# Four buffers for gathered expert rows, and a reordered start of the first attention batch, in a fused attention and expert kernel

**Profile.** The page is one execution under the profiler, slowest core; times in us unless marked ns, Lnnn a source line. Parts: engine busy times, 40 slices in busy tenths (PEclk is TensorE's granted clock), DMA queues, the critical chain, the costliest instruction groups (busy, mean ns, idle before and its releaser), DMA issues.

```text
span 1533.5 us, 18405 instructions
## 1 busy us (share of the span) xinstructions
PE 1386.5 (90%) x6777; PEld 1121.6 (73%) x6777; DVE 948.0 (62%) x1199; ACT 630.4 (41%) x797; POOL 319.4 (21%) x247
## 2 busy tenths in 40 slices
PE   5889999999999999998997779877788999999998
PEld 4668787777878787876886657755566778888886
DVE  5467777677776867774572646554557664555543
ACT  3354554545455555453210546554556621011100
POOL 1001102020202020103217323334344111111110
PEclk9989999999999999998999889888898999999999
DMA  6967778686878686695645698797886788888884
GB/s 226 272 195 248 218 245 259 206 257 209 251 236 263 218 266 215 209 218 171 196 137 159 191 300 228 201 297 209 246 260 169 250 290 262 240 240 244 259 256 130
DMA packets 216840, 350.59 MB, mean 229 GB/s; under 512 B 26992, under 2 KB 129392, under 8 KB 207088
## 3 DMA queue, kind: packets, MB, share of 16 engines
q1 hardware_dynamic: 198192, 282.31, 61.0%
q0 software_dynamic: 10528, 52.85, 11.4%
q10 hardware_dynamic: 8064, 14.68, 2.8%
HBM read 266.11 MB, written 99.41 MB: 238 GB/s over the span
## 4 chain that ended last, share of the span: by engine, by line
PE 32%; DMA 12%; DVE 4%; ACT 3%; issue 2%; POOL 2%; SPq 1%; ACTq 0%; POOLq 0%; DVEq 0%
PE scores L821 10%; PE scores L822 9%; PE scores L823 9%; DMA b_in<-in_bT_dram,brow_i 6%; DMA res<-x_scratch 4%; ACT b_hl L1029 2%; POOL hs_scratch L1566 1%; PE work L857 1%; DMA w_in<-in_wT_dram 1%; PE work L858 1%; DVE b_hl L1410 1%; DVE a_l L1368 1%; SPq L561 1%; DVE w_l L1361 1%; DMA a_in<-xT_scratch 1%
## 5 line engine op out<-in xcount | busy, mean ns | idle before, releaser
L821 PE MATMUL scores<-w_h,a_h 128*128 128x512 f32 x896 | 359.0, 401 | 60.8 <-DVE a_l L1368 56.6
L822 PE MATMUL scores<-w_l,a_h 128*128 128x512 f32 x896 | 355.1, 396 | 0.0
L823 PE MATMUL scores<-w_h,a_l 128*128 128x512 f32 x896 | 354.8, 396 | 0.0
L821 PEld LDWEIGHTS scores<-w_h,a_h 128*128 128x128 f32 x896 | 171.8, 192 | 103.8 <-DVE a_l L1368 51.3
L1014 ACT ACTIVATE a_h<-a_in 128x512 fp32r<-128x512 f32 x168 | 93.9, 620 | 314.6 <-DMA a_in<-xT_scratch 204.6
L1368 DVE TENSOR_TENSOR a_l<-a_in,a_h 128x512 fp32r<-128x512 f32 x168 | 130.4, 824 | 124.8 <-ACT a_h L1014 120.6
L823 PEld LDWEIGHTS scores<-w_h,a_l 128*128 128x128 f32 x896 | 171.2, 191 | 38.9
L822 PEld LDWEIGHTS scores<-w_l,a_h 128*128 128x128 f32 x896 | 171.8, 192 | 37.6
L691 PE MATMUL scores<-ctxT_h,nT_h 128*112 128x494 f32 (+1 forms) x512 | 175.0, 342 | 10.1 <-DVE ctxT_l L1119 6.7
L1129 DVE TENSOR_TENSOR raw_l<-raw_in,val_h 128x512 fp32r<-128x512 f32 x192 | 154.9, 826 | 45.5 <-ACT val_h L945 45.3
L790 PE MATMUL scores<-val_h,eT_h 128*112 128x512 f32 (+1 forms) x384 | 159.5, 415 | 19.2 <-DVE raw_l L1129 17.5
(11 more groups left out here) (153 smaller groups left out, 1903.6 us busy)
## 6 DMA issues: line engine op xcount, KB each, us to landing
ctxT_in<-in_ctxT_dram SPq DMA_DIRECT2D x64, 750.0 KB, 6.6
a_in<-xT_scratch SPq DMA_DIRECT2D x42, 1024.0 KB, 9.4
raw_in<-in_ctx_dram SPq DMA_DIRECT2D x32, 1280.0 KB
w_in<-in_wT_dram SPq DMA_DIRECT2D x32, 512.0 KB, 11.1
x<-in_x_dram SPq DMA_DIRECT2D x8, 1792.0 KB, 10.6
xT_scratch<-xT_st SPq DMA_DIRECT2D x8, 1792.0 KB, 11.8
res<-x_scratch SPq DMA_DIRECT2D x56, 256.0 KB, 7.9
y_add<-y_scratch SPq DMA_DIRECT2D x56, 256.0 KB, 5.5
```

The source lines that it names most:

```text
L821: pe.matmul(o, ah, wh, start=(k == 0), stop=False)
L822: pe.matmul(o, ah, wl, start=False, stop=False)
L823: last = pe.matmul(o, al, wh, start=False, stop=(k == KD - 1))
```

**Old kernel.**

| what | before |
|---|---|
| median of three runs | 1538.42 us |
| the profiled execution | 1535.22 us, span 1533.5 us |
| busy PE / DVE / ACT / POOL | 1386.5 / 948.0 / 630.4 / 319.4 us |
| bytes moved | 350.59 MB, mean 229 GB/s |
| software DMA queue (gathers and scatters) | 52.85 MB, 11.4% of 16 engines |
| granted TensorE clock, mean | 0.957 |

**Reference program.**

```python
x = x + attention(layernorm(x), ctx)            # softmax(q @ ctx.T) @ ctx, no scaling
h = layernorm(x)
base_out = einsum('bsi,oi->bso', h, base_w) + base_b
res_hidden = einsum('bsi,ri->bsr', h, A)        # R = 64
probs = softmax(einsum('bsi,ei->bse', h, router_w))
topw, topi = top_k(probs, 2)                    # E = 16, weights made to sum to 1
delta = einsum('bse,bsr,eor->bso', combine(topw, topi), res_hidden, B)
x = x + base_out + 0.5 * delta
```

**Modification.** b_in gets four buffers in place of two: it spans 128 partitions, and each slot uses the lower or the upper 64 (halves). The first four gathers are issued together, and later ones run six slots ahead of the scatter, not four. The scatter of the hidden rows moves from tiles 7 to 10 to tiles 6 to 9, the first expert preparation from tile 10 to 11, and the slots are spread as two each on tiles 12 and 13 and three each on tiles 14 to 26 (before: three each on 11 and 12, none on 13 and 14, four on 15, three each on 16 to 26). In the first batch the first two context blocks are split ahead of the transposes' copies, only two of four transpose groups stand in front of the scores, the other two go between the score blocks, and the loads of the values stand earlier in the queue.

```diff
...
     SG = 4
+    BR = 4
     GROUPS = -(-SL // SG)
...
         ends_at = over([at_nT[0] + 4 * E * E], "ends_at", [R, SL, E])
-        b_in = over(at_nT, "b_in", [R, 2, D])
+        b_in = over(at_nT, "b_in", [P, 2, D])
         routes = list(at_nT)
...
-            if stage == "pre" and n >= 2:
-                return scores[:, n - 2, :]
             return work[:, slot_of(stage, name, n), :]
...
         s_bank = scores[:, 0, BANK:2 * BANK]
+
+        def halves(s):
+
+            same, other = slice(0, R), slice(R, P)
+            return (same, other) if s % BR < 2 else (other, same)
...
         yrow_ready = sem("yrow_ready")
-        b_loaded = [sem(f"b_loaded{i}") for i in range(2)]
+        b_loaded = [sem(f"b_loaded{i}") for i in range(BR)]
         b_high = sem("b_high")
...
         HID_TAIL_AT, HN_TAIL_AT = 1, 6
-        HR_AT, ROUTE_AT, COUNT_AT, PLACE_AT, SCATTER_AT = 3, 4, 6, 6, (7, 8, 9, 10)
-        Y_FIRST_AT = 10
-        ROUTING = (ROUTE_AT, ROUTE_AT + 1, PLACE_AT)
+        HR_AT, ROUTE_AT, COUNT_AT, PLACE_AT, SCATTER_AT = 3, 4, 6, 6, (6, 7, 8, 9)
+        Y_FIRST_AT = 11
+        ROUTING = (ROUTE_AT, ROUTE_AT + 1, PLACE_AT, Y_FIRST_AT)
...
         Y_TILES, n = {}, 0
-        for g in (11, 12) + tuple(range(TT + 1, 2 * TT - 1)):
-            count = min(4 if g == TT + 1 else 3, SL - n)
+        for g in range(TT - 2, 2 * TT - 1):
+            count = min(2 if g < TT else 3, SL - n)
             Y_TILES[g] = list(range(n, n + count))
...
         assert n == SL
-        Y_BEHIND = {3: (3, 8, 13), 4: (2, 6, 10, 14)}
+        Y_BEHIND = {2: (4, 11), 3: (3, 8, 13)}
...
                     load_ctxT(b, j)
-                if first:
-                    for c in range(1, CH):
-                        load_raw(0, c)
-                else:
+                    if first and j - LR + 2 < CH:
+                        load_raw(0, j - LR + 2)
+                if not first:
                     raw_again(b - 1, CH - 1)
...
                 load_ctxT(0, j)
+            sp.dma_start(ar_in[:, :, :], arT).then_inc(ar_loaded, 16)
             load_raw(0, 0)
-            sp.dma_start(ar_in[:, :, :], arT).then_inc(ar_loaded, 16)
+            load_raw(0, 1)
             one(0, "first")
...
                         x2T_of(stage, b, b - 1, x2, (X2T_BEFORE.index(j),))
+                    if stage == "first" and j in (1, 2):
+                        first_rows(j + 1)
                     pe.wait_ge(ctx_ready, b * NPC + j + 1)
+                    if stage == "first" and j % 2 == 0:
+                        pe.wait_ge(drained, job_no("pre", 0, "qT", j // 2) + 1)
                     for k in range(CP * j, CP * j + CP):
...
-            pe.wait_ge(ident_ready, 2)
-            for n in range(NX):
+            def first_rows(n):
+
                 for q in range(NQ):
                     pe.wait_ge(ln1_first[q], n + 1)
+                if n >= 2:
+                    take(job_no("pre", 0, "qT", n))
                 transpose_rows("pre", 0, "qT", xn, n)
+
+            pe.wait_ge(ident_ready, 2)
+            first_rows(0)
+            first_rows(1)
             one(0, "first")
...
             def one(b, stage):
-                for j in range(0 if stage == "first" else HR, NPC):
+                for j in range(HR, NPC):
                     ctx_high(b, j)
+                    if stage == "first" and j in (2, 3):
+                        high("pre", 0, "qT", j, four_blocks(nT_h, j), 2, 2 * LQ)
                     if stage != "first" and j in (3, 4):
...
             def expert_high(s):
-                act.wait_ge(b_loaded[s % 2], (s // 2 + 1) * 16)
+                act.wait_ge(b_loaded[s % BR], (s // BR + 1) * 16)
                 at_least(act, y_done, (s - 1) * NC)
-                act.activation(b_hl[0:R, s % 2, :], b_in[:, s % 2, :], ACT.Copy).then_inc(b_high, 1)
+                same, other = halves(s)
+                act.activation(b_hl[same, s % 2, :], b_in[same, s % 2, :], ACT.Copy).then_inc(b_high, 1)
...
-            for n in range(NX):
+            for j in range(HR):
+                ctx_high(0, j)
+            for n in range(2):
                 high("pre", 0, "qT", n, four_blocks(nT_h, n), 2, 2 * LQ)
...
                 if g == Y_FIRST_AT:
-                    slots_high(0)
                     expert_high(0)
                     expert_high(1)
+                    slots_high(0)
                 for s in Y_TILES.get(g, []):
...
                 for j in range(NPC):
-                    if j >= HR or stage == "first":
+                    if j >= HR:
                         ctx_low(b, j)
+                    if stage == "first" and j in (2, 3):
+                        low("pre", 0, "qT", j, four_blocks(nT_h, j), four_blocks(nT_l, j), 2, 2 * LQ)
...
                 dve.wait_ge(b_high, s + 1)
-                dve.tensor_tensor(b_hl[R:P, s % 2, :], b_in[:, s % 2, :], as_f32(b_hl[0:R, s % 2, :]),
+                same, other = halves(s)
+                dve.tensor_tensor(b_hl[other, s % 2, :], b_in[same, s % 2, :], as_f32(b_hl[same, s % 2, :]),
                                   ALU.subtract).then_inc(b_ready, 1)
...
                                   ALU.add).then_inc(ln1_first[0], 1)
-            for n in range(NX):
+            ctx_low(0, 0)
+            for n in range(2):
                 low("pre", 0, "qT", n, four_blocks(nT_h, n), four_blocks(nT_l, n), 2, 2 * LQ)
+            ctx_low(0, 1)
             dve.wait_ge(consts_ready, 1 + E)
...
                 if g == Y_FIRST_AT:
-                    slots_low(0)
                     expert_low(0)
                     expert_low(1)
+                    slots_low(0)
                 for s in Y_TILES.get(g, []):
...
             def load_expert(s):
-                if s >= 2:
-                    pool.wait_ge(b_ready, s - 1)
+                if s >= BR:
+                    pool.wait_ge(b_ready, s - BR + 1)
                 else:
                     pool.wait_ge(route, PLACED)
-                pool.indirect_dma_start(b_in[:, s % 2, :], None, bT.rearrange("e r d -> (e r) d"),
+                same, other = halves(s)
+                pool.indirect_dma_start(b_in[same, s % 2, :], None, bT.rearrange("e r d -> (e r) d"),
                                         bass.IndirectOffsetOnAxis(ap=brow_i[:, s:s + 1], axis=0)
-                                        ).then_inc(b_loaded[s % 2], 16)
+                                        ).then_inc(b_loaded[s % BR], 16)
...
                         pool.wait_ge(fresh_stored, 16)
-                        load_expert(0)
-                        load_expert(1)
+                        for s in range(BR):
+                            load_expert(s)
                     per = -(-2 * TT // len(SCATTER_AT))
...
                 if g == Y_FIRST_AT:
-                    load_expert(2)
-                    load_expert(3)
+                    load_expert(BR)
+                    load_expert(BR + 1)
                 for s in Y_TILES.get(g, []):
                     scatter_out(s)
-                    if s + 4 < SL:
-                        load_expert(s + 4)
+                    if s + BR + 2 < SL:
+                        load_expert(s + BR + 2)
```

**Outcome.** The edit saved 5.0% of the run time.

| | before | after |
|---|---|---|
| median of four runs | 1534.84 us (1529.47 to 1540.98) | 1458.39 us (1453.22 to 1463.9) |
| ratio of the two | | 0.9501, 95% interval 0.9447 to 0.9556 |
| profiled execution | 1535.22 us, span 1533.5 us | 1453.22 us, span 1451.5 us |
| busy PE / DVE / ACT / POOL | 1386.5 / 948.0 / 630.4 / 319.4 us | 1365.1 / 950.6 / 634.3 / 325.4 us |
| bytes moved, mean rate | 350.59 MB, 229 GB/s | 350.59 MB, 242 GB/s |

The kernel became 76 us faster with the same bytes and nearly the same work on every engine; TensorE's own busy time fell by 21 us because its clock was higher. The profiled execution after is the fastest of its four, so the two spans lie 82.0 us apart.

A forecast was written before the change was run, and what follows sets the result against it. The prediction took TensorE to bound the kernel, with the change acting in two stretches where it does not run freely. Its terms, 35 + 15 - 5 + 10 = 55 us, gave 1483 us, range 1452 to 1512 us.

The forecast's parts named there:

- The gather term: Expert-slot tiles: gathers issued two slots sooner cover a landing; 35 us, some 30 from a_l waits, the rest from the clock.
- The fear of the queues: Expert-slot stretch: neither floor (248 us traffic, 243 us matmuls) is reached, since the same bytes in less time land later.
- The schedule term: Second stage: the earlier scatter and later first slot remove TensorE's 15.4 us wait for hs; 15 us gained.
- 5 us given back at tiles 13 and 14: Slots now stand on these tiles, where the next column chunk's weights are loaded and split; 5 us lost.
- The first batch, 10 us: First batch: scores start about 4 us sooner; values and next rows landing sooner give perhaps 6 us.
- The strongest way to a slower kernel: Two more gathers in flight delay activations' and residuals' loads, tile 14 waits for weights; about 1548 us; slower by over 1%: 0.02.

**Why the direction was right and the gain larger than forecast.**

The forecast was 1483 us, a sum of four terms worth 55 us; measured were 1458.39 us, which is inside the stated range of 1452 to 1512 us but near its lower end, and 76 us.

**The main cause.** GpSimd issues its work in program order, and on every tile the bias add of a coming tile stood ahead of the scatters and gathers of expert rows. In the kernel before it waited 82 us in ten pieces of up to 11.6 us for those tiles' residuals, so gathers left late; ScalarE then waited up to 12.6 us for one, with the next tile's activations and the copies of results to y_out behind it, and TensorE up to 10.6 us for the activations. A lead of six slots instead of four covers the lateness, and the third and fourth buffer are there only so that the lead can be longer. Four kernels show it, all with the new schedule and the new first batch: four buffers and a lead of six took 1458.39 us; four buffers and a lead of four 1507.91 us; two buffers and a lead of four 1508.66 us; two buffers, a lead of four and the bias add behind the gathers 1465.09 us. In the changed kernel GpSimd stands at the residuals longer than before (100 us in ten pieces), and it costs TensorE no wait for activations. The Trainium skill, page "PSUM — Partial Sum Buffer", section "Engine vs sequencer instructions", says that the queues of ScalarE, VectorE and GpSimd are strict FIFO; the trace agrees, with a gather issued 1.5 us behind the end of a bias add that had waited 8.9 us.

**The gather term, 35 us, was too small.** The prediction said that two slots more of lead cover a landing, that 30 of the 48.3 us of TensorE's waits for a_l (the low part of a tile's activations) go, and some 5 us of clock. In the changed kernel no wait for a_l is left between the routing and the last slot, and the clock there went from 0.88 to 0.96, which took 15.0 us off TensorE's busy time. The lead and buffers alone, on the old kernel, brought 36.6 us, as the term had it; taken out of the changed kernel they cost 50.3 us. It also put the lateness on the landing (5 to 12.9 us), where the issue behind the residual cost most: with two buffers, moving the bias add alone won back 43.6 of 50.3 us while the landing stayed (8.6 and 9.2 us in the median).

**The fear of the queues was too large.** The prediction held the gain down because the same bytes in less time land later. They did: the median gather went from 8.0 to 10.4 us. But the lead hides it, and the DMA share could rise from 0.76 to 0.90 in the stretch.

**The schedule term, 15 us for the wait for the hidden rows (hs) less 5 us given back at tiles 13 and 14, was right in both halves; what the sum missed is that schedule and gathers help each other.** The wait for hs went from 15.4 to 1.6 us, and the new wait for weights at tile 14 is there, 5.3 us. With two buffers the new schedule gave what was forecast: the kernel with everything but the four buffers and the longer lead gained 23 us, of which 13 were the first batch's. With four it gave more: the kernel with the four buffers and the longer lead alone took 1495.26 us, 36.9 us above the changed kernel; less 13 us for the first batch, 24 us are left. In that kernel TensorE waited 21.2 us for hs, not 15.4, and 10.3 us for weights, not 3.8: tiles that no longer wait for gathers arrive sooner at what the old schedule has not ready. In the kernel with two buffers and the new schedule, the wait for weights at tile 14 was 13.8 us, not 5.3, because late gathers stood ahead of ScalarE's copies of them. So gathers and schedule are worth about 63 us together and 36.6 and 10 us one by one, and most of the 21 us by which the sum fell short lies here. The size is rough: it is a difference of medians, and kernels with the same code from tile 9 on differed by up to 11 us in that stretch.

**The first batch, 10 us, was about right in sum and wrong in its parts.** The prediction gave 4 us to scores that start sooner and 6 us to values and rows that land sooner. The scores did start 4.6 us sooner (23.72 to 19.08 us), but TensorE began the outputs at 63.80 us, against 63.49 us before: the early start was given back, 3.7 us of it in a new wait for a context block. The new order of loads does that; with the new transposes and the old loads the outputs began at 61.25 us. The 12.5 us came from the queue nearly alone. The next batch's rows were requested at 37.7 us instead of 51.1 us; the rows of the residual, requested at 55 us in both kernels, landed in 16.5 us instead of 34.1 us; and VectorE's waits of 4.9 and 7.3 us for the two went. With the old order of loads alone the kernel took 1469.06 us and began the second batch's first transposes 11.8 us later; with all transposes in front again it took 1462.42 us and began them 2 us later.

**The strongest way to a slower kernel** was that more gathers in flight delay the activations' and residuals' loads. ScalarE's wait for a_in did grow, from 14.2 to 31.7 us, without a wait of TensorE for a_l behind it, and tile 14 did wait for its weights, but for 5.3 us. The 1548 us given for this case were not worked out from any row.

**What to carry to other kernels.**

When an engine waits for a transfer, look first at when it was issued and what stood ahead of it on the issuing engine; a wait for an unrelated transfer there is a delay that neither bandwidth nor a free buffer cures. It can be cured by issuing further ahead, which needs the buffers, or by moving the waiting operation behind the issue, which needs nothing. A wait that changes its name when the order behind it changes, as a_l became y_out, has its cause further up. A wait that the profile names "issue" can be one for another engine: look up the line of the program in front of it before it is left out of a sum. And a reordering at the start is judged by what the next batch's first matmul gains, not by when the first one starts: here 4.6 us at the first scores came to nothing at the first outputs.

**What the runs showed of the hardware.**

- One gather of 64 rows of 8 KB (512 KB) took 5.6 us at least and 10.4 us in the median to land while the DMA share was 0.90. An estimate from the Trainium skill, page "DMA: Bandwidth & Descriptors", section "Anatomy of one DMA — SWDGE (gpsimd) path", which gives 2.0 us and bytes over 436 GB/s for one DMA, is 3.2 us; beside this traffic the shortest landing is 1.8 times and the median 3.3 times that, and the measurement decides.
- The gather's own instruction on GpSimd took 0.92 us in the median, its landing eleven times that (10.4 us). The Trainium skill, page "Perfetto Trace Analysis", section "DMA Instruction — SWDGE (GPSIMD)", says that the profiled end is that of writing the descriptors; the trace agrees.
- Long pauses of TensorE cost more than their own length. Before the change, with one pause of 15.4 us and five of 6.5 to 10.6 us in the 17 tiles up to the last slot, the granted clock there was 0.88 and TensorE was busy 299.3 us; after it, with pauses of at most 5.3 us, the clock was 0.96 and the same matmuls took 284.3 us. With two buffers and the bias add moved, TensorE's waits between 811 and 1240 us were at most 5.6 us and the granted clock from 930 to 1120 us 0.99; with pauses of up to 10 us every second tile it was 0.86. The matmul that followed a pause of 9.42 us took 0.80 us, twice the mean of 0.40 us.
